# A graph kernel: the places of edges in source order, moved from the attention pass to the scatter pass

**Profiler page.** The page is one execution under the profiler, slowest core; times in us unless marked ns, Lnnn a source line. Parts: engine busy times, 40 slices in busy tenths (PEclk is TensorE's granted clock), DMA queues, the critical chain, the costliest instruction groups (busy, mean ns, idle before and its releaser), DMA issues. The chain is left out here.

```text
span 3430.4 us, 54925 instructions
## 1 busy us (share of the span) xinstructions
PE 1810.0 (53%) x9969; PEld 1671.6 (49%) x9969; DVE 1952.2 (57%) x4934; ACT 1330.9 (39%) x3873; POOL 2360.7 (69%) x2463
## 2 busy tenths in 40 slices
PE   3277777777777734343333333320556555656553
PEld 3276776776677733233233223320455555555553
DVE  6877767777767684222222222220777776777677
ACT  1154444444444631000000000000677777777662
POOL 2777777777767315777777777777577777777771
PEclk8577667677767866665665665665787877777776
DMA  4333333333333136475566655652766666566551
GB/s 117 63 72 74 70 70 70 66 72 68 69 66 64 39 88 180 142 197 161 158 161 170 162 158 161 175 127 60 200 184 182 169 169 179 163 172 170 163 144 49
DMA packets 685049, 430.91 MB, mean 126 GB/s; under 512 B 185620, under 2 KB 643630, under 8 KB 684718
## 3 DMA queue, kind: packets, MB, share of 16 engines
q1 hardware_dynamic: 603666, 255.15, 30.5%
q0 software_dynamic: 78336, 170.81, 18.2%
q10 hardware_dynamic: 2716, 1.37, 0.1%
HBM read 349.12 MB, written 77.99 MB: 125 GB/s over the span
## 5 line engine op out<-in xcount | busy, mean ns | idle before, releaser
L1588 POOL DMA_INDIRECT rows_by_src<-cross,idx_s x784 | 750.8, 958 | 293.3 <-issue 287.8
L798 POOL DMA_INDIRECT ring<-h_rows,src_idx x784 | 756.1, 964 | 272.8 <-issue 234.2
L1475 POOL DMA_INDIRECT share<-x_rows,src_idx x784 | 739.8, 944 | 263.4 <-issue 223.1
L1729 PE MATMUL bank<-acc_odd,OT_s 128*128 x1664 | 358.8, 389 | 695.1 <-DVE OT_s L1699 548.0
L1729 PEld LDWEIGHTS bank<-acc_odd,OT_s 128*128 128x128 f32 x1664 | 319.8, 273 | 734.6 <-issue 721.3
L1926 DVE TENSOR_TENSOR acc<-acc,bank 128x128 f32 x1664 | 464.9, 287 | 203.7 <-issue 118.9
L2000 PE MATMUL bank<-share,O_c 128*128 128x128 f32 x1568 | 307.1, 357 | 474.0 <-DVE share L1970 465.7
L1704 DVE TENSOR_TENSOR cross<-ea_s,bank 128x512 f32<-128x512 f32 x208 | 143.1, 688 | 722.1 <-DMA rows_by_src<-cross,idx_s 652.3
L2000 PEld LDWEIGHTS bank<-share,O_c 128*128 128x128 f32 x1568 | 266.5, 256 | 509.8 <-DVE share L1970 411.1
L1611 ACT COPY cross<-srcT 128x4 f32<-128x4 f32 x196 | 38.0, 197 | 912.1 <-DMA rows_by_src<-cross,idx_s 912.1
L1262 PE MATMUL bank<-ring,O_b 128*128 128x136 f32 x1664 | 341.3, 363 | 94.0 <-DVE ring L1155 85.3
(11 more groups left out here) (301 smaller groups left out, 2574.0 us busy)
## 6 DMA issues: line engine op xcount, KB each, us to landing
srow<-rows_by_src SPq DMA_DIRECT2D x98, 576.0 KB
dstR<-in_dst SPq DMA_DIRECT2D x98, 512.0 KB, 9.4
ea_s<-in_ea SPq DMA_DIRECT2D x98, 512.0 KB, 11.9
ea_c<-in_ea SPq DMA_DIRECT2D x98, 512.0 KB
ring<-h_rows,src_idx POOLq DMA_INDIRECT x784
rows_by_src<-cross,idx_s POOLq DMA_INDIRECT x784, 4.1
share<-x_rows,src_idx POOLq DMA_INDIRECT x784
ef<-in_ea SPq DMA_DIRECT2D x49, 128.0 KB
```

Of the source, the lines that this page charges most:

```text
L798: nc.gpsimd.indirect_dma_start(ring[:, x % RING, s, :], None, m.H, bass.IndirectOffsetOnAxis(ap=at, axis=0)).then_inc(rows_in[x % RING], 16)
L1475: nc.gpsimd.indirect_dma_start(m.got_rows[:, k, s, :], None, m.X1, at).then_inc(m.got[2 * QUADS + QUADS * k + q], 16)
L1588: p.indirect_dma_start(m.S, bass.IndirectOffsetOnAxis(ap=at, axis=0), cross[:, k, s, :], None).then_inc(put[k][q], 16)
L1729: last = nc.tensor.matmul(bank[q][:, u * P:(u + 1) * P], OT[:, k, QUAD * q + u, :], m.x1[:, bass.ds(blocks[u], 1), :].rearrange("p b f -> ...
```

**Timings so far.**

| what | us |
|---|---|
| time, median of 3 (lowest to highest) | 3432.46 (3431.9 to 3439.92) |
| the profiled execution: time / span | 3432.16 / 3430.4 |
| busy PE, VectorE (DVE), ScalarE (ACT), GpSimd (POOL) | 1810.0, 1952.2, 1330.9, 2360.7 |
| attention pass: first and last start of a gather (L798) | 63.2, 1161.4 |
| attention pass: first and last start of a weighing (L1155) | 179.7, 1226.9 |
| 500 to 600 us: busy PE, VectorE, GpSimd | 75.43, 71.84, 72.96 |
| scatter pass: first and last start of an indirect write (L1588) | 1306.7, 2355.9 |
| 1400 to 1800 us: busy PE, VectorE, GpSimd (317 operations of GpSimd) | 135.51, 99.39, 303.39 |

**Computes.**

```python
# first layer: 8 heads of 16
score = leaky_relu(s_src[src] + s_dst[dst] + edge_score)
seg_max = maximum(segment_max(score, dst), 0.0)
exp_s = exp(score - seg_max[dst])
w = exp_s / (segment_sum(exp_s, dst)[dst] + 1e-9)
x = layernorm(x + elu(segment_sum(h[src] * w, dst)))
# second layer: both directions of each edge
out = segment_sum(x[src] * edge_attr_128, dst)
out = out + segment_sum(x[dst] * edge_attr_128, src)
x = layernorm(x + out)
```

**Modification.** The buckets are no longer ranked in the attention pass. The places are worked out by rows instead: for one group of 16 tiles, VectorE compares each edge's block with all 49 blocks (128 x 784), counts, TensorE adds up the counts of the rows above and of the groups before, and VectorE forms the place from this base and a prefix count. The first two groups are placed in the attention pass, at beats 5 and 6; the others in the scatter pass, one in each group and a second one in every third group. The indices of the indirect writes, formed by GpSimd for all tiles at once before, are formed by VectorE group by group, and GpSimd waits for them. The places are written to memory at group 37 and the border places are read from group 38 on, four in each step, where they were read from group 10 on, two in each step. Some semaphores are merged, and `blk`, the running counts (`run`) and the triangular matrix (`above`) live for the whole kernel.

```diff
+B_BASE, B_IOTA, B_ZERO = 400, 449, 511
+BUCKET_PARTS = [(0, 25), (25, BLOCKS)]
+
+
+def buckets_of(hit):
+
+    return hit.rearrange("p (n s) -> p n s", s=G)
+
+
+def count_rows(m, v, link, hit, bank, rowc, g):
+
+    n_s = [P, BLOCKS, G]
+    link(v.tensor_tensor(buckets_of(hit), m.blk[:, G * g:G * (g + 1)].unsqueeze(1).to_broadcast(n_s),
+                         bank[:, B_IOTA:B_IOTA + BLOCKS].unsqueeze(2).to_broadcast(n_s), ALU.is_equal))
+    return v.tensor_reduce(rowc, buckets_of(hit), AX.X, ALU.add)
+
+
+def base_of_rows(nc, m, bank, rowc):
+
+    base = bank[:, B_BASE:B_BASE + BLOCKS]
+    nc.tensor.matmul(base, m.above[:, :], rowc, start=True, stop=False)
+    return nc.tensor.matmul(base, m.const[:, C_ONE:C_ONE + P], m.run[:, :], start=False, stop=True)
+
+
+def place_rows(m, v, link, hit, upto, bank, rowc, ahead, g):
+
+    base, zero = bank[:, B_BASE:B_BASE + BLOCKS], bank[:, B_ZERO:B_ZERO + 1]
+    v.tensor_tensor(m.run[:, :], m.run[:, :], rowc, ALU.add)
+    link(v.tensor_tensor_scan(upto, hit, zero.to_broadcast([P, TILES]), 0.0, ALU.add, ALU.add))
+    link(v.tensor_tensor_scan(ahead, rowc, zero.to_broadcast([P, BLOCKS]), 0.0, ALU.add, ALU.add))
+    link(v.tensor_tensor(ahead, ahead, rowc, ALU.subtract))
+    link(v.scalar_tensor_tensor(base, base, -1.0, ahead, ALU.add, ALU.subtract))
+    for lo, hi in BUCKET_PARTS:
+        here, place = buckets_of(upto)[:, lo:hi, :], buckets_of(bank[:, 0:(hi - lo) * G])
+        link(v.tensor_tensor(place, here, base[:, lo:hi].unsqueeze(2).to_broadcast([P, hi - lo, G]), ALU.add))
+        link(v.tensor_tensor(here, buckets_of(hit)[:, lo:hi, :], place, ALU.mult))
+    link(v.tensor_reduce(m.posn[:, G * g:G * (g + 1)], upto.rearrange("p (n s) -> p s n", s=G), AX.X, ALU.add))
...
-        TABLES, RANKED_EARLY = 3, 4
+        TABLES, PLACED_AT = 3, (5, 6)
         ENDS_FROM = 8
-        assert RANKED_EARLY + GROUPS - DG >= BLOCKS
         rank_bank, zero_bank = bank[6][:, 0:HALF], bank[6][:, 4 * P - 1:4 * P]
-        base_bank, start_bank = bank[6][:, 0:BLOCKS], bank[6][0:RES, 2 * P:2 * P + 1]
...
-                self.bucket = x - DG + RANKED_EARLY if DG <= x < DG + BLOCKS - RANKED_EARLY else None
...
-                def rank_scan(n, half):
-
-                    base = so_far[:, :] if half else base_p[:, n:n + 1]
-                    link(v.tensor_tensor_scan(rank_bank, hit[:, n % 2, half * HALF:(half + 1) * HALF], zero_bank.to_broadcast([P, HALF]), base, ALU.add, ALU.add))
-
-                def rank_keep(n, half):
-
-                    here = slice(half * HALF, (half + 1) * HALF)
-                    if half == 0:
-                        v.tensor_copy(so_far[:, :], rank_bank[:, HALF - 1:HALF])
-                    elif n + 1 < BLOCKS:
-                        v.tensor_scalar(hit[:, 1 - n % 2, :], blk[:, :], float(n + 1), None, ALU.is_equal)
-                    link(v.copy_predicated(m.posn[:, here], hit[:, n % 2, here], rank_bank))
-
-                def rank_bucket(n):
-                    for half in range(2):
-                        rank_scan(n, half)
-                        rank_keep(n, half)
+                def first_places(g):
+
+                    if g == 0:
+                        v.tensor_copy(bank[6][:, B_IOTA:B_IOTA + BLOCKS], iota[:, 0:BLOCKS])
+                        link(v.memset(zero_bank, 0.0))
+                    count_rows(m, v, link, hit[:, :], bank[6], rowc[:, :], g).then_inc(places_ready, 1)
+                    dve.wait_ge(places_psum, 4 + g)
+                    place_rows(m, v, link, hit[:, :], trow[:, :], bank[6], rowc[:, :], ahead[:, :], g)
 
                 def place(b):
                     if b.x == 0:
@@ -984,8 +1010,8 @@
                         last_of_blocks()
                     elif b.x == TABLES:
                         bucket_tables(1)
-                        for n in range(RANKED_EARLY):
-                            rank_bucket(n)
+                    elif b.x in PLACED_AT:
+                        first_places(PLACED_AT.index(b.x))
...
-                        if ranks:
-                            rank_bucket(b.bucket)
...
-                        if ranks:
-                            rank_scan(b.bucket, 0)
                         sums(b.before, 0)
-                        if ranks:
-                            rank_keep(b.bucket, 0)
                         sums(b.before, 1)
-                        if ranks:
-                            rank_scan(b.bucket, 1)
                         sums(b.before, 2)
                         if b.starts:
                             scores(b)
-                        if ranks:
-                            rank_keep(b.bucket, 1)
...
+                        pe.wait_ge(places_ready, 4 + PLACED_AT.index(b.x))
+                        base_of_rows(nc, m, bank[6], rowc[:, :]).then_inc(places_psum, 1)
...
-        SPOTS_FROM = 10
-        PUT_LINKS = 7
+        TURNS = {4: 0, 10: 1, 16: 2, 22: 3, 28: 4, 34: 5, 35: 6}
+        POS_AT, SPOTS_FROM = 37, 38
+        PUT_LINKS = 2
+        placed_by = lambda g: g + 2 + g // 3
+        by_rows = bank[5]
...
-                        if g == SUPERS + 2:
+                        if g == POS_AT:
...
-                        if SPOTS_FROM <= g < SPOTS_FROM + RES // 2:
-
-                            r = 2 * (g - SPOTS_FROM)
-                            for u, tile in enumerate(tiles_of_step(nc, sp, m.ttab, r)):
+                        if SPOTS_FROM <= g < SPOTS_FROM + RES // 4:
+                            r = 4 * (g - SPOTS_FROM)
+                            for u, tile in enumerate(tiles_of_step(nc, sp, m.ttab, r) + tiles_of_step(nc, sp, m.ttab, r + 2)):
                                 sp.dma_start(spot[:, r + u, :], tile_rows(m.pos_d.rearrange("(e o) -> e o", o=1), tile)).then_inc(res_in, 16)
...
-                link(p.tensor_tensor(aside[:, 0:TILES], aside[:, 0:TILES], m.posn[:, :], ALU.subtract))
-                link(p.tensor_tensor(away[:, :], away[:, :], aside[:, 0:TILES], ALU.mult))
-                link(p.tensor_tensor(away[:, :], away[:, :], m.posn[:, :], ALU.add))
-                link(p.tensor_copy(idx[:, :], away[:, :]))
-                link(p.tensor_tensor(aside[:, G:G + RES], aside[:, G:G + RES], m.posn[:, G:G + RES], ALU.add))
                 assert link.n == PUT_LINKS
                 for g in range(ALLG):
                     k = g % 2
                     if g == GROUPS:
                         pool.wait_ge(res_ready, 1)
+                    if g < GROUPS:
+                        pool.wait_ge(idx_ready, g + 1)
...
-                    if g - 2 <= SUPERS:
-                        act.wait_ge(pos_psum, g - 1)
-                        nc.scalar.copy(posT[0:WIDTH(g - 2), g - 2, :], bank[4][0:WIDTH(g - 2), 0:P]).then_inc(pos_ready, 1)
+                    if g - 1 in TURNS:
+                        d = TURNS[g - 1]
+                        act.wait_ge(pos_psum, d + 1)
+                        nc.scalar.copy(posT[0:WIDTH(d), d, :], bank[4][0:WIDTH(d), 0:P]).then_inc(pos_ready, 1)
...
+                def indices(link, g):
+
+                    here = slice(G * g, G * (g + 1))
+                    dve.wait_ge(put_link, PUT_LINKS)
+                    link(v.tensor_tensor(to_aside[:, :], aside[:, here], m.posn[:, here], ALU.subtract))
+                    link(v.tensor_tensor(to_aside[:, :], to_aside[:, :], away[:, here], ALU.mult))
+                    v.tensor_tensor(idx[:, here], to_aside[:, :], m.posn[:, here], ALU.add).then_inc(idx_ready, 1)
+
+                def count(g):
+
+                    if g < GROUPS:
+                        count_rows(m, v, link, hit[:, :], by_rows, rowc[:, :], g).then_inc(rows_counted, 1)
+
+                def place(g):
+
+                    if g < GROUPS:
+                        dve.wait_ge(rows_based, g - 1)
+                        place_rows(m, v, link, hit[:, :], upto[:, :], by_rows, rowc[:, :], ahead[:, :], g)
+                        indices(link, g)
...
+                    if n in (4, 5):
+                        indices(link, n - 4)
...
+                    count(placed_by(g))
                     for q in range(QUADS):
                         if g >= 2:
                             put_before(dve, g, q)
                         dve.wait_ge(spread_done, QUADS * g + q + 1)
                         v.tensor_tensor(cross[:, k, QUAD * q:QUAD * (q + 1), 0:FEAT], quad_of(ea[:, k, :, :], q), as_quad(bank[q]), ALU.mult).then_inc(back_ready, 1)
-                    if 1 <= g <= SUPERS + 1:
-
-                        d = g - 1
+                        if q == 1:
+                            place(placed_by(g))
+                            if g % 3 == 2:
+                                count(placed_by(g) + 1)
+                    if g % 3 == 2:
+                        place(placed_by(g) + 1)
+                    if g in TURNS:
+
+                        d = TURNS[g]
...
+                        x = placed_by(g) + q // 2
```

(73 more changed lines are left out.)

**Effect.** Change in run time: -1.6%.

The changed kernel took 3378.29 us (median of 4, 3372.91 to 3381.25) beside 3432.18 us for the kernel before: a ratio of 0.9844, 95% interval 0.9825 to 0.9863, or 54 us less. The profiled execution took 3372.91 us with a span of 3371.1 us, 59.3 us under the span of before; it is the fastest of the four, and the 54 us are the difference of the medians.

What follows compares the result with a forecast made beforehand. GpSimd's indirect transfers were taken to pace two of three large stages, and VectorE and TensorE working in turns the attention stage from 500 us on. Sum: 3432 - 72 (attention) + 5 (scatter) = 3365 us, range 3315 to 3425.

Steps and rivals of the forecast that it cites:

- The scatter pass takes the working out of the places, 418 us of VectorE, for nothing: Scatter stage: transfers alone set the pace, so about 47 placings of 8 to 9 us, some 400 us, hide behind them.
- 5 us lost at the start of the scatter pass and at the late loads of the border places: Scatter stage: its start and the late loads of border places were put at 5 us lost.
- The attention pass gives back 72 us, as 1.6 us in each of 45 beats: Attention stage: of 3.8 us of ranking removed per beat, 1.6 us counts as gain; 45 beats give 72 us.
- GpSimd without its 48 us of waits "leaves room" for 72 us: Attention stage: GpSimd's own end, without its 48 us of waiting for TensorE's products, still allows the 72 us gain.
- The strongest way to a slower kernel: Scatter stage: GpSimd waits about 8 us in each of 16 two-placing groups (128 us), ending near 3490 us; slower given 0.08.

**Why the prediction was right in the sum and not in each term.**

The main cause, outright: the 54 us come from taking 4.0 us of VectorE work for each group of 16 tiles, the ranking, out of an attention pass in which that work made the arithmetic slower than the gathers. In the profiled executions GpSimd's waits for TensorE there fell from 48.2 to 0.9 us, and the lag of the last sum behind the last gather fell by 13.0 us. With the ranking passes put back alone, the waits rose to 70.2 us and the kernel took 3455.8 us. The granted clock between 500 and 1000 us moved along (0.73 before, 0.77 after, 0.69 with the passes back), and what share of the gain goes through it is not shown.

- **The scatter pass takes the working out of the places, 418 us of VectorE, for nothing: right.** The forecast said that writes pace this pass and that a placing of 8 to 9 us a group fits behind them. A placing took 8.9 us, and the pass took 1049.2 us before and 1049.1 us after. What was mis-sized is the room: the forecast spoke of a VectorE busy for 5 of 20 us and a buffer of about 35 us, but while the places were worked out VectorE waited only 19.5 us in 692 for the writes. With the larger passes of each placing done twice, 5.5 us more for each, the pass grew by 229 us. The change stands just inside its limit.
- **5 us lost at the start of the scatter pass and at the late loads of the border places: near in size by luck, elsewhere in place.** The start of the scatter pass cost 0.5 us, the late loads made VectorE wait 6.0 us and GpSimd not at all. What was lost stands at places that the forecast did not name: 1.2 us before the first gather and 2.6 us at the end of the kernel.
- **The attention pass gives back 72 us, as 1.6 us in each of 45 beats (one group each): right way, wrong form.** In the profiled executions the pass's last sum starts 62 us earlier (1174.0 us in place of 1236.2). That 72 came so near was luck, as no row gave the share of 1.6 in 3.8 us. The step that failed is the rate: it took a share of every microsecond removed for a gain. In fact the gain ends where the gathers' own pace begins. With half of the ranking passes put back (1.8 us a beat) the kernel took 3375.5 us, the same as without; with 0.9 us of weighing taken away it took 3375.3 us, the same again; with all of them back, 3455.8 us.
- **GpSimd without its 48 us of waits "leaves room" for 72 us: this was the limit itself.** The first to the last gather takes 1047.8 us, 1.26 us for each of 832, and with less VectorE work it stayed at 1047.3 us. By the forecast the last gather would have started at 1113 us (1161.4 less 48.2) and the last weighing at 1155 us (1226.9 less 72), 42 us behind it. The gather came at 1112.2 us, but the weighing at 1165.3 us, 53 us behind. So the 48 us that GpSimd had waited, a row of the page before, and what went from the lag behind the last gather (74.8 us to the last sum, now 61.8) make the gain.
- **The strongest way to a slower kernel, GpSimd held for 8 us in each of 16 groups of the scatter pass by a second placing: did not happen.** The kernel has 11 groups with a second placing and not 16, as it places 47 groups in 36. After its first write GpSimd waited 3.4 us in the whole pass for VectorE's products (67.6 us, of which 64.2 us stand before the first write).

From the first to the last gather after the change GpSimd is busy for 795.5 of 1047.8 us, 76%, and yet it sets the pace: 0.944 us of busy time and 0.30 us of "issue" follow each other without a gap. The Trainium skill (Perfetto Trace Analysis, section "Identifying the Most-Contended Engine") takes the occupancy of GpSimd as a fair measure of how close it is to its roofline; here the measurement decides, and this stream of indirect transfers was at its limit at 76%. The Trainium skill (Perfetto Trace Analysis, section "DMA Instruction — SWDGE (GPSIMD)") says that such an instruction's reported end is the end of making descriptors, not of moving data; the trace agrees, with 958 ns for a write on GpSimd and a median of 4.3 us until it has landed.

**What to carry to other kernels.**

When an engine that issues transfers waits for the arithmetic, look at two numbers: how long it waits, and how far the arithmetic lags behind its last transfer. In this kernel lighter arithmetic brought back that wait and a part of that lag, and work taken off past that point brought nothing. Read the pace of such an engine from start to start, not from its busy share. Work moved behind a stream of transfers was free here up to the time the engine still waited for that stream in the very stretch where the work was put, and that wait, not the average of the pass, is the number to compare it with.

**What the runs showed of the hardware.**

- Where GpSimd waited for nothing else, an indirect transfer of 128 rows cost it 1.25 to 1.26 us from start to start in all three passes, whether VectorE beside it was busy for 25% or for 83% of the stretch (scatter pass, 1400 to 1800 us, before and after: 317 and 318 operations of GpSimd in 400 us).
- A prefix scan of 784 numbers in one piece took 1.78 us, and two halves of 392, ending in a PSUM bank, 2.07 us. A sum over 128 x 784 into 49 numbers, read in order from int32, took 0.97 us, and one into 16 numbers, read with a stride of 16 numbers from f32, 1.46 us; which of the two differences counts was not separated.
- TensorE's mean granted clock between 500 and 1000 us was 0.73 before and 0.77 after, with nearly the same busy time (374 and 377 us) and 126 more matrix operations in it. TensorE waited less for VectorE's weighing (20.9 us in place of 42.0) but more for ScalarE's `OT_b` (60.3 us in place of 40.7), so what moved the clock is not shown.
- The tail behind the last gather went with the granted clock. In the kernel with the placing done twice, whose attention pass is that of the changed kernel, the last sum started 73.5 us behind the last gather at a clock of 0.67 (TensorE busy for 64.8 us with 338 operations); in the changed kernel it was 61.8 us at 0.83 (49.7 us with 313).
